# The state parts of an own chunk are added on TensorE, so that y takes one table and one product of C

### Which function is being tuned?

```python
def ssm(u):                       # u: [4, 4096, 2048], 32 complex states
    Lam_bar = exp(Lam * Delta)
    Bu = einsum('bld,nd->bln', u, (Lam_bar - 1) / Lam * B)
    xs = scan(x[t] = Lam_bar * x[t-1] + Bu[t])
    return 2 * real(einsum('bln,dn->bld', xs, C)) + D * u

def ffn(x):                       # 2048 -> 5632 -> 2048, weights int - 128
    return qlinear(silu(qlinear(x, gate)) * qlinear(x, up), down)

x = x + layernorm(ssm(layernorm(x)))
x = x + layernorm(ffn(layernorm(x)))
```

### Which lines change?

The four state groups of an own chunk are first added in pairs on TensorE: an fp32 product with a constant matrix (two identity halves, twice) writes the sum of the scan result's halves to both halves of the bank of the product with B, just ahead of the carry product. The multiply by a table, one for cosine and sine together, then reads PSUM, makes one bf16 tile, and stands behind the carry copy on VectorE. y is one product a quarter with one arrangement of C. GpSimd makes the merge matrix and the joined table, and loads one table of C fewer. The next product with B waits for the multiply, as it writes the same bank.

```diff
...
@@ -135,6 +132,7 @@
     sinraw = vf32(132, 256)
     sinb = vf32(133, 256)
     ddiag = vbf(134, 2048)
+    sintab = vf32(139, 256)
     dcol = vf32(138, 16)
 
     def y4(p, ti):
...
@@ -480,10 +483,17 @@
                         ALU.add).then_inc(tabs_ok, 1)
         g.tensor_tensor(rmat[:, 32:64], rmat[:, 32:64], tmp2[:, :],
                         ALU.add).then_inc(tabs_ok, 1)
-        g.tensor_scalar(costab[:, :], cosraw[:, :], c_s1, None,
-                        ALU.mult).then_inc(tabs_ok, 1)
-        g.tensor_scalar(sintab[:, :], sinraw[:, :], -2.0, None,
-                        ALU.mult).then_inc(tabs_ok, 1)
+        g.tensor_tensor(merge[:, 0:64], id_f[:, 0:64], id_f[:, 64:128],
+                        ALU.add).then_inc(tabs_ok, 1)
+        g.tensor_tensor(merge[:, 64:128], id_f[:, 0:64], id_f[:, 64:128],
+                        ALU.add).then_inc(tabs_ok, 1)
+        g.tensor_scalar(ytab[:, :], cosraw[:, :], c_s1, None,
+                        ALU.mult).then_inc(coef_p, 1)
+        g.tensor_scalar(sintab[:, :], sinraw[:, :], c_s2, None,
+                        ALU.mult).then_inc(coef_p, 1)
+        g.wait_ge(coef_p, 26)
+        g.tensor_tensor(ytab[:, :], ytab[:, :], sintab[:, :],
+                        ALU.add).then_inc(tabs_ok, 1)
 
     def emit_gpsimd(g):
         g.memset(id_f[:, :], 1.0).then_inc(konst, 1)
...
@@ -801,6 +810,7 @@
             if blk >= 1:
                 t.wait_ge(rot_ok, blk)
                 t.wait_ge(carry_ok, blk)
+                t.wait_ge(cs_ok, own_before(blk))
             for kt in range(16):
                 mm = t.matmul(bu_bank(q)[:, 0:BLK],
                               bt[:, kt * 128:(kt + 1) * 128],
@@ -810,10 +820,15 @@
                     mm.then_inc(bu_mm, 1)
 
         def carry(q, b):
+
+
             blk = blk0(q) + b
             if blk == 0:
-                t.wait_ge(tabs_ok, 6)
+                t.wait_ge(tabs_ok, 7)
             t.wait_ge(scan_ok, blk + 1)
+            if b % 2 == 1:
+                t.matmul(bu_bank(q)[:, 0:BLK], merge[:, :], zst[:, :],
+                         start=True, stop=True)
             t.matmul(bu_bank(q)[:, 511:512], rmat[:, :],
                      zst[:, BLK - 1:BLK], start=True,
                      stop=True).then_inc(carry_mm, 1)
@@ -822,9 +837,9 @@
             go = OT[q] + k
             own = go // 2
             if go == 0 and qu == 0:
-                t.wait_ge(c_in, 32)
+                t.wait_ge(c_in, 16)
             if qu == 0:
-                t.wait_ge(cs_ok, 2 * (own + 1))
+                t.wait_ge(cs_ok, own + 1)
             n = 4 * (go - NO[0]) + qu
             if q == 1 and n == 0:
                 t.wait_ge(x1_ok, NO[0])
@@ -833,9 +848,7 @@
             tk = slice((k % 2) * 128, (k % 2) * 128 + 128)
             dq = slice(qu * 512, qu * 512 + 512)
             t.matmul(y_bank(q, k, qu), cz[own % 2][:, tk], w1[:, dq],
-                     start=(q >= 1), stop=False)
-            t.matmul(y_bank(q, k, qu), sz[own % 2][:, tk], w2[:, dq],
-                     start=False, stop=True).then_inc(y_mm, 1)
+                     start=(q >= 1), stop=True).then_inc(y_mm, 1)
 
         def skip_products(k):
 
@@ -970,7 +983,9 @@
     def emit_vector(v):
         for qd in range(4):
             pr = slice(32 * qd, 32 * qd + 32)
-            v.memset(c_s1[pr, :], (2.0, -2.0, 2.0, -2.0)[qd]).then_inc(
+            v.memset(c_s1[pr, :], (2.0, -2.0, 0.0, 0.0)[qd]).then_inc(
+                signs, 1)
+            v.memset(c_s2[pr, :], (0.0, 0.0, -2.0, -2.0)[qd]).then_inc(
                 signs, 1)
             v.memset(c_m1[pr, :], (1.0, 1.0, 0.0, 0.0)[qd]).then_inc(
                 signs, 1)
...
@@ -1079,34 +1094,21 @@
             if blk >= 1:
                 v.wait_ge(carry_ok, blk)
             v.wait_ge(rot_ok, blk + 1)
-            if blk >= 1 and own_before(blk) >= 1:
-                v.wait_ge(cs_ok, 2 * own_before(blk))
             v.tensor_tensor_scan(zst[:, :], rtab[:, :], prod[:, :], zinit,
                                  ALU.mult, ALU.add).then_inc(scan_ok, 1)
-            if b % 2 == 1:
-                v.wait_ge(scan_ok, blk + 1)
-                go = OT[q] + 2 * (b // 2)
-                i = (go // 2) % 2
-                if go >= 4:
-                    v.wait_ge(y_mm, 4 * (go - 2))
-                v.tensor_tensor(cz[i][:, :], costab[:, :], zst[:, :],
-                                ALU.mult).then_inc(cs_ok, 1)
-                v.tensor_tensor(sz[i][:, :], sintab[:, :], zst[:, :],
-                                ALU.mult).then_inc(cs_ok, 1)
 
         def carry_copy(q, b):
             blk = blk0(q) + b
             v.wait_ge(carry_mm, blk + 1)
             v.tensor_copy(zinit, bu_bank(q)[:, 511:512]).then_inc(carry_ok,
                                                                   1)
-
-        def own_before(blk):
-            n = 0
-            for q in range(NP):
-                for b in range(NO[q]):
-                    if blk0(q) + b < blk and b % 2 == 1:
-                        n += 1
-            return n
+            if b % 2 == 1:
+                go = OT[q] + 2 * (b // 2)
+                if go >= 4:
+                    v.wait_ge(y_mm, 4 * (go - 2))
+                v.tensor_tensor(cz[(go // 2) % 2][:, :],
+                                bu_bank(q)[:, 0:BLK], ytab[:, :],
+                                ALU.mult).then_inc(cs_ok, 1)
 
         def y_evac(q, k, half):
             go = OT[q] + k
@@ -1417,8 +1419,7 @@
     b4 = np.concatenate([bre, bim, bim, bre], 0)
     bt = np.ascontiguousarray(
         b4.T.reshape(16, 128, 128).transpose(1, 0, 2)).reshape(128, D)
-    ca = np.ascontiguousarray(np.concatenate([cre, cim, cre, cim], 0))
-    cb = np.ascontiguousarray(np.concatenate([cim, cre, cim, cre], 0))
+    ca = np.ascontiguousarray(np.concatenate([cre, cim, cim, cre], 0))
     p3 = np.ascontiguousarray(np.tile(np.stack([
         np.asarray(L0_attn_Lambda_unconstrained_re, np.float32),
         np.asarray(L0_attn_Lambda_im, np.float32),
...
```

More of the change, by code:

```diff
@@ L70, in build_program @@
     din("ca", [128, D], F32)
-    din("cb", [128, D], F32)
     din("p3", [128, 3], F32)
@@ L102, in build_program @@
     cz = [vbf(78, 256), vbf(78.5, 256)]
-    sz = [vbf(79, 256), vbf(79.5, 256)]
     h2 = [vbf(80, 512), vbf(81, 512)]
@@ L106, in build_program @@
     w1 = vbf(86, 2048)
-    w2 = vbf(90, 2048)
     tab4 = vf32(94, 256)
-    costab = vf32(95, 256)
-    sintab = vf32(96, 256)
+    ytab = vf32(95, 256)
+    merge = vf32(96, 128)
     rtab = vf32(97, 256)
@@ L177, in build_program @@
     zinit = col(172)
+    c_s2 = col(181)
     c_dimn, c_c1l, c_ta, c_tb = col(173), col(174), col(175), col(176)
@@ L325, in blk0, with own_before @@
         return OT[q]
+    def own_before(blk):
+        return blk // 2
     def emit_sync(q_):
@@ L446, in coefficients @@
         mul(c_dim, c_dimn, c_rden)
-        g.wait_ge(signs, 12)
+        g.wait_ge(signs, 16)
         g.wait_ge(coef_p, 11)
@@ L551, in emit_gpsimd @@
         g.dma_start(w1[:, :], d_in["ca"]).then_inc(c_in, 16)
-        g.dma_start(w2[:, :], d_in["cb"]).then_inc(c_in, 16)
         for hb in range(RING[0]):
@@ L1073, in scan @@
             if blk == 0:
-                v.wait_ge(tabs_ok, 6)
+                v.wait_ge(tabs_ok, 7)
             else:
@@ L1438 @@
             u=mine, uprev=before, wg=wg, wu=wu, wd=wd, sg=sg, su=su, sd=sd,
-            drep=drep, dcol=dcol, bt=bt, ca=ca, cb=cb, p3=p3))
+            drep=drep, dcol=dcol, bt=bt, ca=ca, p3=p3))
     res = run_bass_kernel_spmd(nc, in_maps, core_ids=list(range(8)))
```

### What does the profiler show before the change?

The page is one execution under the profiler, slowest core; times in us unless marked ns, Lnnn a source line. Parts: engine busy times, 40 slices in busy tenths (PEclk is TensorE's granted clock), DMA queues, the critical chain, the costliest instruction groups (busy, mean ns, idle before and its releaser), DMA issues.

```text
span 2037.4 us, 28926 instructions; the slowest of 8 cores (2024.0 to 2037.4 us)
## 1 busy us (share of the span) xinstructions
PE 1945.6 (95%) x11072; PEld 1054.9 (52%) x11072; DVE 700.1 (34%) x1098; ACT 524.2 (26%) x575; POOL 368.0 (18%) x593
## 2 busy tenths in 40 slices
PE   3599999999999999999999999999999999999996
PEld 2488854455444444455444444445444444488852
DVE  5557233443431132353441222252421222131134
ACT  3676300553431000274342000053230000031101
POOL 5134310121312100121221200012111100032200
PEclk9799999999999999999999999999999999999998
DMA  7978986744466533674546643283466544299854
GB/s 203 303 235 299 366 314 218 275 166 148 164 225 221 184 143 112 217 262 173 172 159 234 221 166 147 94 306 131 160 206 212 191 155 149 79 350 393 290 218 164
DMA packets 87252, 429.22 MB, mean 211 GB/s; under 512 B 10192, under 2 KB 10192, under 8 KB 67024
## 3 DMA queue, kind: packets, MB, share of 16 engines
q0 software_dynamic: 74880, 342.39, 48.3%
q1 hardware_dynamic: 12240, 84.99, 12.2%
HBM read 225.76 MB, written 33.55 MB: 127 GB/s over the span
## 4 chain that ended last, share of the span: by engine, by line
PE 87%; DMA 5%; DVE 3%; ACT 2%; issue 2%; DVEq 0%; ACTq 0%; SPq 0%; POOLq 0%
PE ps L959 30%; PE ps L918 27%; PE ps L930 26%; DMA arena<-wg 4%; PE ps L788 2%; PE ps L805 2%; DVE arena L1053 1%; DMA arena<-wu 1%; PE ps L835 1%; PE ps L837 1%; ACT arena L687 0%; DMA arena<-uprev 0%; ACT L758 0%; ACT arena L649 0%; DVE arena L1177 0%
## 5 line engine op out<-in xcount | busy, mean ns | idle before, releaser
L918 PE MATMUL ps<-arena 128*128 128x512 bf16 (+1 forms) x3520 | 648.4, 338 | 10.8 <-DMA arena<-wg 7.8
L930 PE MATMUL ps<-arena 128*128 128x512 bf16 (+1 forms) x3520 | 646.5, 337 | 4.8 <-DMA arena<-wu 3.8
L959 PE MATMUL ps<-arena 128*128 128x512 bf16 x2816 | 608.6, 379 | 0.0
L918 PEld LDWEIGHTS ps<-arena 128*128 128x128 bf16 x3520 | 345.2, 98 | 280.6 <-issue 15.0
L930 PEld LDWEIGHTS ps<-arena 128*128 128x128 bf16 x3520 | 343.0, 98 | 265.9 <-issue 7.4
L959 PEld LDWEIGHTS ps<-arena 128*128 128x128 bf16 x2816 | 275.5, 98 | 331.9
L758 ACT ACTIVATE arena<-ps,arena 128x512 bf16<-128x512 f32 (+1 forms) x220 | 132.1, 601 | 1220.1 <-PE ps L918 1219.3
L1228 DVE SCALAR_TENSOR_TENSOR arena<-ps,arena 128x512 bf16<-128x512 f32 (+1 forms) x220 | 141.5, 643 | 769.1 <-PE ps L930 736.4
L513 POOL DMA_DIRECT2D arena<-wg x220 | 118.2, 537 | 677.6 <-PE ps L918 583.2
L1237 DVE TENSOR_SCALAR arena<-arena 128x5632 bf16<-128x5632 bf16 x76 | 123.8, 1629 | 317.9 <-DMA arena<-wd 317.9
L518 POOL DMA_DIRECT2D arena<-wu x220 | 121.1, 550 | 521.5 <-PE ps L930 516.6
(11 more groups left out here) (114 smaller groups left out, 613.1 us busy)
## 6 DMA issues: line engine op xcount, KB each, us to landing
arena<-wg POOLq DMA_DIRECT2D x220, 512.0 KB, 4.5
arena<-wu POOLq DMA_DIRECT2D x220, 512.0 KB, 4.0
arena<-wd POOLq DMA_DIRECT2D x76, 1408.0 KB, 6.0
arena<-uprev SPq DMA_DIRECT2D x16, 1024.0 KB, 9.0
arena<-u SPq DMA_DIRECT2D x16, 1024.0 KB, 13.3
x1sp<-arena SPq DMA_DIRECT2D x16, 1024.0 KB, 4.9
arena<-x1sp SPq DMA_DIRECT2D x16, 1024.0 KB, 10.7
out<-arena SPq DMA_DIRECT2D x16, 1024.0 KB, 8.0
```

The lines of the kernel that those rows point to most:

```text
L918: mm = t.matmul(ffn_bank(p, 2 * hb)[:, 0:n_tok], wgb[b][:, kt * 128:(kt + 1) * 128], xnt[p % 2][:, kt * n_tok:(kt + 1) * n_tok], start=(kt ...
L930: mm = t.matmul(ffn_bank(p, 2 * hb + 1)[:, 0:n_tok], wub[b][:, kt * 128:(kt + 1) * 128], xnt[p % 2][:, kt * n_tok:(kt + 1) * n_tok], start ...
L959: mm = t.matmul(s2_bank_ap(p, dg, ti), Hbuf[:, hb * n_tok + ti * 128: hb * n_tok + (ti + 1) * 128], wdp[r][:, o * 512:(o + 1) * 512], star ...
```

### What were the times without the change?

| What | Value |
|---|---|
| Time, median of 3 runs | 2042.53 us |
| Profiled execution, its own time | 2039.08 us |
| Its span, slowest core (others 2024.0 to 2034.7) | 2037.4 us |
| Matmul busy, share of the span | 1945.6 us, 95% |
| VectorE / ScalarE / GpSimd busy | 34% / 26% / 18% |
| TensorE in the chain that ended last | 87% |
| Matmul busy from 0 to 70 us | 21.3 us |
| Matmul busy from 70 to 200 us | 119.8 us |
| Matmul busy from 200 to 900 us | 693.9 us |
| Matmul busy from 900 to 1500 us | 595.8 us |

### What was expected?

The prediction took TensorE to bound the kernel where the change acts: 56 removed products save 12.0 us, merges cost 3.7 us, so 8.3 us less gives 2034.3 us, range 2030 to 2039.5.

### Faster or slower?

About level: a run takes 0.32% less time than it did.

The changed kernel takes 2035.37 us, the median of 20 runs, against 2041.45 us for the kernel before (20 runs). The ratio is 0.9968, with a 95% interval of 0.9959 to 0.9978: 6.5 us faster, between 4.5 and 8.4. The 8.3 us that were forecast lie at the upper edge of that, and 2035.37 lies inside the stated range.

What follows compares the result with a forecast made beforehand.

Steps and rivals of the forecast that it cites:

- The 8.3 us that were forecast: Whole kernel: 12.0 us for products removed less 3.7 us for merges, giving 8.3 us saved.
- the stated range: Whole kernel: time predicted between 2030 and 2039.5 us, around 2034.3 us.
- A product that goes gives back its issue interval: TensorE, making y: each removed second product of C saves 0.215 us start to start, not its recorded 379 ns.
- A merge costs 0.43 to 0.85 us: TensorE, own chunks: each fp32 128x256 merge costs that; seven behind the opening cost 3 to 6 us, taken as 3.7.
- The multiply by the table, now behind the carry copy: VectorE, chunk looked at: copy starts at 124.20 us, multiply takes 0.42, y starts at 128.34; about 3.5 us slack.
- The opening comes out even: Opening, paced by VectorE, ScalarE and DMA: merge and multiply add about 1 us, four fewer y products return about 0.9.
- 56 products count: TensorE behind the opening: 64 removed products less eight of the first two row tiles; 56 x 0.215 = 12.0 us.
- the prediction's own figure of hardly any idle time: TensorE from 200 to 1500 us: matmuls cover 1,289.7 of 1,300 us.
- The strongest way to the other side: Seven chunks: late VectorE copy makes y wait 2.5 us each, 17.5 us; 2054 us with 6 us merges; slower chance 0.05.
- The estimate had added 0.43 us: TensorE, merge: 256 fp32 columns at half the bf16 rate in each of two records, about 0.43 us more.

### Why was the prediction right, and where its sum was too large?

The kernel became 6.5 us faster (ratio 0.9968, 0.9959 to 0.9978) because 64 of the 128 products of C (0.215 us each) went from TensorE, which bounds most of the kernel, and eight fp32 merges (0.44 us each) came in. With a second product a quarter put back and all else left as changed, the kernel took 2045.49 us where the kernel before, timed beside it, took 2043.92, and by the ratio it was 1.2 us above it: the gain is the removed products, and neither VectorE's shorter queue nor the table that is no longer loaded.

- *A product that goes gives back its issue interval (start to start), 0.215 us, where TensorE has no gaps.* Right. In the three 512-token passes the slots of y (the stretch in which y is made between gate and up products) became 2.59, 2.59 and 1.29 us shorter; 16, 16 and 8 products at 0.215 less 2, 2 and 1 merges at 0.44 make 2.56, 2.56 and 1.28. The recorded duration of 379 ns would have promised nearly twice as much for the products. The Trainium skill, in "TensorE: Matmul & The Clock Gate", section "Back-to-back issue gap", gives N/2.4 + 2.5 ns for an isolated product, 216 ns at 512 columns, and about 131 ns in a sustained stream. The trace agrees with the first, 0.215 us between two products of C and 3.45 us, 0.216 each, for a row of 16 gate or up products, and not with the second.
- *A merge costs 0.43 to 0.85 us, taken as 3.7 us for seven.* Right, at the low end: 0.44 us in the trace, 3.1 us for seven. With the merge left out the slots of y shrank by 2.97 us, and the time by 2.7 (uncertain by 3.7).
- *The multiply by the table, now behind the carry copy, has about 3.5 us of slack.* Right behind the opening: it is done 3.6 us before y starts in the chunk looked at, and TensorE waits for it only once, 0.7 us, in the opening.
- *The opening comes out even, as merge and multiply add about 1 us and four fewer products give 0.9 back.* Nearly: it is 0.23 us longer in the mean of the cores.
- *56 products count, all that lie behind the opening.* This is the term that was mis-sized: 48 counted. I took the end of the opening for the start of the stretch that TensorE bounds, though the prediction's own figure of hardly any idle time was read from 200 us on, and from 70 to 200 us matmuls covered 119.8 of 130 us. The 16 products of the first pass lie there, and the groups of the kernel before already showed TensorE idle for 1.9 us ahead of them until VectorE's add of y. The slots in which that pass makes y became 0.84 us shorter instead of 2.56: TensorE reached its waits for VectorE's add of y and for ScalarE's silu earlier and stood there 1.64 us longer. The products of its first two row tiles gave back their 1.72 us less 0.88 for two merges; those of the last two gave nothing. There the norm roots of successive row tiles start 17.27 us apart before and after, as a circle of steps on ScalarE and VectorE takes that long (roots, silu with its table loads, the wide step of a norm, the adds of y, the residual, statistics), while TensorE's work for a tile went from 16.6 to 15.7 us. Putting 32 products into this pass brought that work to 17.45 us, over the circle's time, and made the slots 3.86 us longer, where the same 32 in a 512-token pass cost 6.91. The pass is the exception since its slots hold half of the gate and up work (1.75 us a product instead of 3.45), while the norm steps and adds beside it are as large as ever.
- *The strongest way to the other side, 2.5 us of waiting in each chunk for a late multiply.* It did not occur: VectorE's order put the multiply ahead of the statistics.

With the first pass, the merges and the opening as measured, the sum is 0.84 + 2.59 + 2.59 + 1.29 - 0.23 = 7.1 us, inside the measured interval of 4.5 to 8.4 us. The mean core's span lost just this in the two profiled executions (2031.0 to 2023.9 us), but that is partly luck, as other stretches grew by 4.1 us and shrank by 4.1. At some fixed places there TensorE waits for weights, by amounts that differ from core to core in one execution (from none to 2.4 us at one place in the second pass of the changed kernel) and that moved by about 1 us between two kernels in stretches where they are the same. Such a wait can cost more than its length. TensorE on the slowest core of the changed kernel (start us, duration us, last bracket: idle before):

```profile
598.29 5.30 PE L931 MATMUL ps<-arena 128*128 128x512 bf16 x16 [2.26 <-DMA arena<-wg]
603.42 3.62 PE L943 MATMUL ps<-arena 128*128 128x512 bf16 x16
606.88 3.62 PE L931 MATMUL ps<-arena 128*128 128x512 bf16 x16
```

Behind a wait of 2.26 us the granted clock was 0.50 (1.2 GHz) from 599.3 to 602.5 us, and 16 gate matmuls took 5.13 us from start to start where the next 16 took 3.46: the place cost 3.9 us. The slowest core before had one such place as well, at 227 us, behind a wait of 2.2 us. I can't say from these runs whether the change moved these waits, and so the half microsecond from 7.1 to the middle of the interval stays open.

### What carries over to other kernels?

Price a matmul that is to go by the difference of two starts, and count it only in stages where TensorE has no gaps; look at the share by stage, since one pass with half the tokens can be paced by the engines beside it in a kernel that is 95% TensorE. To find such a stage, compare TensorE's work for one round of the loop with the interval between two starts of the same step: here 15.7 to 16.6 us of work stood in a round of 17.27, and what was taken from that work gave nothing back. A small fp32 product that adds partial results ahead of wide bf16 products paid here, as it halved them: 0.44 us of merge replaced eight products of 0.215 us.

### What did the runs show of the hardware that was not expected?

An fp32 product of 128x256 occupies TensorE for 0.44 us, twice as long as a bf16 product of 128x512 with 0.215 us, and one of 128x1 for 0.14 us; so 256 columns cost about 0.30 us more than one. The estimate had added 0.43 us for the columns to the one-column product. The sum of the two, 0.57 us, is more than the 0.44 measured; how the 0.44 us divides into a fixed part and the columns no run shows.
